# A two-layer cross-attention kernel: step tables for eight kinds of items instead of three, and result halves stored one by one

### What does this kernel compute?

```python
def layer(query, key_value, Wq, bq, Wk, bk, Wv, bv, Wo, bo, gamma, beta):
    Q = split_heads(query @ Wq.T + bq)
    K = split_heads(key_value @ Wk.T + bk)
    V = split_heads(key_value @ Wv.T + bv)
    scores = einsum('bhqd,bhkd->bhqk', Q, K) / sqrt(32)
    ctx = merge_heads(einsum('bhqk,bhkd->bhqd', softmax(scores), V))
    x = query + ctx @ Wo.T + bo
    return layernorm(x) * gamma + beta
x = layer(x, ctx_1024, ...L0...)
x = layer(x, ctx_1024, ...L1...)
```

### Which lines change?

Each table gets 32 rows, four slots for each of eight kinds of items, and a list that says which kind an item is of. Steps that a kind of item doesn't have are left out of its rows. The order changes in nearly every row, on all five engines; no step's instructions change. In `store_result` the wait is moved into the loop, so that each half is stored when that half is ready; before, both waited for the second.

```diff
+PHASES = [0, 1, 2, 2, 2, 2, 2, 3, 4, 5, 6, 6, 6, 6, 6, 6, 7]
 PE_STEPS = table(
...
-    "X0 V0 M1 X1 Y9 X2 S0 Y10 V1 Y11 X3 S1 Y0 X4 Y1 X5 S2 K0 S3 K1 M0 Y2 Y3 X6 X7 S4 Y4 Q T0 X8 Y5 Y6 X9 S5 T1 V2 S6 X10 Y7 X11 Y8 S7",
-    "V0 X0 V1 M1 X1 Y9 Y10 S0 Y11 X2 X3 Y0 S1 K0 X4 S2 Y1 X5 Y2 X6 S3 Q M0 K1 Y3 S4 X7 Y4 Y5 X8 S5 X9 V2 S6 X10 X11 Y6 Y7 S7 Y8",
...
+    "X0 V0 M1 X1 Y9 X2 Y10 Y11 S0 X3 V1 X4 S1 Y0 Y1 Y2 S2 K0 S3 X5 K1 X6 M0 Q Y3 X7 S4 T0 Y4 X8 Y5 S5 V2 X9 X10 Y6 S6 Y7 X11 T1 Y8 S7",
+    "V0 Y9 X0 M1 V1 X1 S0 X2 Y10 Y11 X3 S1 K0 S2 X4 Y0 Y1 X5 Y2 S3 X6 Q Y3 M0 X7 K1 S4 X8 Y4 X9 Y5 S5 V2 X10 S6 X11 Y6 Y7 Y8 S7",
...
+    "V0 M1 X0 X1 Y9 S0 Y10 X2 Y11 X3 S1 Y0 V1 S2 X4 K0 Y1 X5 S3 K1 X6 M0 Y2 Y3 X7 Y4 S4 X8 T0 Q S5 T1 X9 Y5 V2 S6 Y6 Y7 X10 Y8 S7 X11",
+    "Y9 V0 M1 X0 V1 X1 Y10 X2 S0 Y11 X3 K0 S1 Y0 X4 Y1 X5 S2 Q X6 Y2 S3 K1 Y3 M0 X7 Y4 S4 X8 Y5 Y6 X9 S5 V2 S6 Y7 Y8 X10 X11 S7",
...
@@ class Item @@
         def at(self, g):
 
-            return g + UNITS * (1 - self.first + self.tail)
+            return g + UNITS * PHASES[self.lo]
...
             def store_result(it, count):
 
-                sp.wait_ge(out_ready, count)
                 dst = out[it.i - 2 - B] if it.lo > B + 1 else x1[it.i - 2]
                 for t in range(2):
+                    sp.wait_ge(out_ready, count - 1 + t)
                     sp.dma_start(dst[t * QH:(t + 1) * QH, :], y_sb[0:QH, t, :]).then_inc(out_stored, 16)
```

### What did one profiled run look like?

How to read it: one execution, slowest core, us unless ns; L and a number is a source line. 1 busy time by engine, 2 the same in 40 slices (tenths; PEclk the granted TensorE clock), 3 DMA queues, 4 the chain that set the end, 5 groups by cost and what they waited for, 6 DMA issues and landing times.

```text
span 1495.4 us, 31387 instructions
## 1 busy us (share of the span) xinstructions
PE 1441.6 (96%) x10944; PEld 1378.8 (92%) x10944; DVE 973.5 (65%) x1457; ACT 1074.5 (72%) x2354; POOL 1053.5 (70%) x936
## 2 busy tenths in 40 slices
PE   6999999999999999999999999999999999999995
PEld 5899999999999999999999999999999999999983
DVE  4466666767657576676866657666676757657564
ACT  3577777777767777777777777777777777777763
POOL 2477776768677676777767768677777767777663
PEclk9799999999999999999999999999999999999997
DMA  6557646655656646657557566556557457555532
GB/s 181 100 120 124 151 101 119 141 94 139 119 119 128 109 115 121 146 128 154 111 128 156 128 137 134 92 135 110 127 105 132 102 98 156 99 117 132 103 64 56
DMA packets 141323, 180.65 MB, mean 121 GB/s; under 512 B 43240, under 2 KB 96616, under 8 KB 141168
## 3 DMA queue, kind: packets, MB, share of 16 engines
q1 hardware_dynamic: 141168, 178.64, 57.9%
HBM read 56.64 MB, written 11.24 MB: 45 GB/s over the span
## 4 chain that ended last, share of the span: by engine, by line
PE 39%; DMA 4%; SPq 3%; ACT 2%; DVE 1%; issue 1%; POOL 1%; DVEq 0%; POOLq 0%; ACTq 0%
PE proj L545 7%; PE proj L547 7%; PE proj L546 7%; PE sc L648 5%; PE pv L663 5%; PE pv L664 4%; DMA q_stack<-stage_hi 3%; PE sc L626 3%; PE sc L627 2%; SPq L455 2%; SPq L457 1%; POOL e_lo L998 1%; DMA sums<-pv_sb 1%; ACT e_hi L793 1%; ACT e_ring L796 1%
## 5 line engine op out<-in xcount | busy, mean ns | idle before, releaser
L998 POOL TENSOR_TENSOR e_lo<-e_ring,e_hi 125x448 fp32r<-125x448 f32 x756 | 902.6, 1211 | 345.7 <-ACT e_ring L796 276.5
L865 DVE TENSOR_REDUCE row_max<-sc 112x1 fp32r<-112x752 f32 x512 | 479.8, 937 | 359.0 <-PE sc L627 357.3
L793 ACT ACTIVATE e_hi<-sc 125x448 fp32r<-125x448 f32 x768 | 420.9, 548 | 151.9 <-PE pv L664 92.0
L796 ACT ACTIVATE e_ring<-sc 125x448 f32<-125x448 f32 x768 | 424.3, 552 | 1.0 <-DVE e_lo L919 1.0
L663 PE MATMUL pv<-e_hi,v_sb 125*65 125x224 f32 x1536 | 352.4, 267 | 9.5 <-POOL e_lo L998 8.4
L664 PE MATMUL pv<-e_lo,v_sb 125*65 125x224 f32 x1536 | 350.3, 266 | 0.0
L648 PE MATMUL sc<-q_stack,k_stack 128*125 128x224 f32 x1536 | 281.5, 277 | 1.1 <-ACT e_ring L796 0.5
L648 PEld LDWEIGHTS sc<-q_stack,k_stack 128*125 128x125 f32 x1536 | 233.5, 188 | 7.1 <-ACT e_ring L796 4.6
L545 PE MATMUL proj<-w_hi,c_hi 128*125 128x256 f32 x768 | 222.1, 289 | 9.3 <-DVE w_lo L855 6.7
L663 PEld LDWEIGHTS pv<-e_hi,v_sb 125*65 125x65 f32 x1536 | 210.1, 137 | 16.3 <-issue 13.8
L547 PE MATMUL proj<-w_lo,c_hi 128*125 128x256 f32 x768 | 217.5, 283 | 0.0
(11 more groups left out here) (80 smaller groups left out, 2200.7 us busy)
## 6 DMA issues: line engine op xcount, KB each, us to landing
k_stack<-stage_hi SPq DMA_DIRECT2D x256, 187.5 KB, 4.4
k_stack<-stage_lo SPq DMA_DIRECT2D x128, 187.5 KB, 4.9
raw<-in_ctx_t SPq DMA_DIRECT2D x62, 375.0 KB, 4.1
q_stack<-stage_hi SPq DMA_DIRECT2D x256, 56.0 KB, 4.3
pv_wide<-pv_sb SPq DMA_DIRECT2D x128, 112.0 KB, 2.6
raw<-in_w_pieces SPq DMA_DIRECT2D x28, 256.0 KB, 3.1
q_stack<-stage_lo SPq DMA_DIRECT2D x128, 56.0 KB, 4.1
pv_wide<-inverse SPq DMA_DIRECT2D x64, 112.0 KB, 2.5
```

Of the source, the lines that this page charges most:

```text
L793: nc.scalar.activation(e_hi[:, c % 4, :], src, ACT.Exp, scale=SCALE).then_inc(e_hi_act, 1)
L796: nc.scalar.activation(e_ring[0:KEYS, c % 3, :], src, ACT.Exp, scale=SCALE).then_inc(exp_done, 1)
L865: nc.vector.tensor_reduce(row_max[0:QH, j // 2, qt, j % 2:j % 2 + 1], sc[0:QH, 0:2, 0:SPAN], AX.XY, ALU.max).then_inc(max_done, 1)
L998: nc.gpsimd.tensor_tensor(e_lo[:, c % 4, :], e_ring[0:KEYS, c % 3, :], f32(e_hi[:, c % 4, :]), ALU.subtract).then_inc(e_lo_pool, 1)
```

### What were the times without the change?

| what | value |
|---|---|
| median of three | 1498.66 us |
| the profiled execution, its own time | 1497.14 us |
| its span in the profile | 1495.4 us |
| TensorE matmuls, busy | 1441.6 us (96%), 10944 of them |
| ScalarE, busy | 1074.5 us (72%) |
| GpSimd, busy | 1053.5 us (70%) |
| VectorE, busy | 973.5 us (65%) |
| TensorE waits by the profile, largest | low halves of exponentials from GpSimd, 8.4 us in 22 waits |

### What was predicted before the run?

Between start and drain the kernel was taken as bound by TensorE, with only its waits removable: 1498.66 - 6 (waits in the middle) - 0.6 (one store issue), about 1492 us, with a range of 1484 to 1501 us.

### Faster or slower?

Run time stayed within half a per cent, down by 0.37%.

| | before | after |
|---|---|---|
| median, 17 runs each | 1499.14 us | 1493.33 us |
| range | 1496.55 to 1501.63 | 1488.20 to 1497.93 |
| profiled execution, its own time | 1497.14 us | 1491.56 us |
| its span | 1495.4 us | 1489.8 us |
| TensorE matmuls, busy | 1441.6 us | 1437.8 us |

The ratio is 0.9963 (95% interval 0.9953 to 0.9973): faster by 0.37%, 5.5 us. The runs of after spread over 10 us, so single profiles have to be read with care.

The account below looks back on a forecast made before the run.

Parts of the forecast that it names:

- the 6 us of the middle: Around the change of layers and one earlier stretch: new orders take about 6 us net of TensorE's waits.
- four stretches of the middle: Three stretches within 595 to 865 us and one at 415 to 505: 8.3 us idle, of which 7.2 us can go.
- The waits named there: In the middle: 3.1 us for row maxima, 1.9 us for GpSimd's low halves of exponentials; asking later can cover them.
- The other side's mechanism: Fifteen-odd full items: new orders each bring one or two new waits, middle uncured, near 1506 us; slower by over 0.2%: 0.18.
- Storing the halves singly: At the end: first store issued while the second half is being finished; one issue of about 0.6 us leaves.
- The start and most of the drain are chains of transfers that stay: At both ends of the kernel: transfer chains stay; only one store issue of about 0.6 us leaves the end.

### Why was the prediction right in the number and wrong in the place?

**The outcome and its cause.** The kernel became faster by 0.37% (1499.14 to 1493.33 us); a second comparison of the whole change gave 0.9981 of the time before (interval 0.9965 to 0.9997), so 2.8 us instead of 5.5. The gain is at the two ends of the kernel: with the new orders for the first two items, the last item and the last round alone, and the halves stored singly, it took 0.9974 of the time before (0.9959 to 0.9989); with the new orders for the thirteen items between alone it took 1.0006 (0.9992 to 1.0021). The profiles agree. Read at equal amounts of TensorE's work, the first 5% takes 99.8 us with the new orders there and 101.1 with the old, the last 5% 97.5 against 100.2, and the 90% between 1294.6 against 1294.0 (means of three to six profiles each).

**The number.** 1492 us was forecast, with 1484 to 1501; 1493.33 was measured. That it came so close is luck: the 6 us of the middle did not come, and gains at the ends, for which the sum had 0.6 us, stood in their place.

**The step that failed** is the largest term: four stretches of the middle hold 7.2 us of TensorE's waits that better orders can take, about 6 us net. The waits named there went much as forecast, from 6.92 to 2.63 us of idle time between 595 and 865 us, the wait for row maxima from 3.1 to 0.2 us. But they did not become time. The stretch behind them, 865 to 955 us, went from 0.45 to 2.57 us of idle time, 1.6 us of it one new wait for a row maximum. Over 595 to 955 us TensorE idles 6.6 us on average in six profiles with the old orders and 5.3 us in four with the new, so 1.3 us is left of what was taken; and with the new orders for items 7 to 9 alone the kernel took 0.9998 of the time before (0.9987 to 1.0009). I had cut the sum where the bad stretches ended, and so did not ask where a wait that is taken away comes back.

**The other side's mechanism** (all full items get new orders that bring small waits of their own) exists, at a smaller size. From the last row maximum of one item's first slot to that of the next, a calm item of layer 0 took 293.33 to 382.57, 89.2 us, before, and 293.04 to 383.00, 90.0 us, after. The old order in turn loses more in the next item (382.57 to 474.56, 92.0 us, against 90.0 after). Both differences come back in the averages of the other profiles, and they about cancel: with the new orders for the twelve ordinary items alone the kernel took 0.9989 (0.9977 to 1.0000). The 1506 us given for this side doesn't follow from its own terms, either: fifteen items with one wait of 1 us each would have ended near 1513.7 us, and 1506 is half a wait for each.

**Storing the halves singly: right, and of the size forecast.** 0.6 us was forecast, one issue. From the start of finishing the last result to the end of the span it is 5.07 us before and 4.44 us after, and the first store is issued 0.78 us after that start instead of 1.44. The same 0.78 stands in all five profiles that store the halves singly, and the same 1.44 in the six that don't.

**"The start and most of the drain are chains of transfers that stay": wrong for the drain, open for the start, and the sum had no term for either.** With the new orders for the last item and the last round, the last 5% of TensorE's work takes 2.7 us less, the 0.6 us of the stores among them. One transfer of that chain became shorter: before, SyncE issued the 448 KB load of the residual ahead of the 3.5 KB transfer of the sums, on which everything behind waits, and from the issue of that small one to the next issue took 2.63 us; one unit earlier in the same trace, with no such load ahead, it took 1.37 us. The new order issues the load 11.9 us ahead of the small transfer, and the step takes 1.37 us. All profiles repeat this: 2.35 to 2.63 us in the six with the old order of the drain, 1.37 or 1.38 in the five with the new. The Trainium skill, "DMA: Bandwidth & Descriptors", section "Two DMAs through the same engine are not ordered", says that descriptors of one queue on one DMA engine start in order; the trace agrees in so far as the small transfer behind the large one landed later (2.61 us against 1.36 on the chain that ended last).

But these 1.26 us are not simply a part of the 2.7. Behind the last unit's first transfers 2.5 us are saved in all: 1.26 there, 0.7 because the last projection ran at the full clock, and 0.6 by the stores. Those first transfers, though, come 13.82 us behind those of the unit before, against 11.48 with the old order, so that from the unit before's transfers to the end of the span it is 34.0 us before and 33.8 after. Most of the 2.7 us lies ahead of them: from 95% of the work to that point it is 66.3 us before and 63.5 after. Which wait went there is not shown.

At the start the new orders change how long TensorE runs at its lower clock. Over all runs the mean granted clock was 0.9934 with both ends new (0.9934 again for the whole change, 0.9927 the second time), 0.9921 with only the first item new and 0.9927 with the first two, and 0.9899 to 0.9910 before. In the profiles, 17.1 us at half clock in the first 60 us goes with 79.9 to 80.2 us to a fixed point of the work, 10.2 us with the old orders with 78.2 and 78.3, and 6.8 us, seen only with the new ones, with 76.9. One profile doesn't fit: with only the first item new it had 10.2 us and took 80.5.

**What stays open** is how the gain of the ends divides. The first two items' orders alone measured 0.9998 (0.9986 to 1.0011), the last item's and the drain's alone 0.9992 (0.9980 to 1.0003): smaller together than the 0.9974 of both, though within the intervals. That the higher clock at the start is what makes the start faster is read from profiles, not isolated by a run; the clock was not held or lowered by itself, and the two kernels in which only the start was new had the higher clock, while the intervals of their times held 1. Nor did a run move the load of the residual alone, or store the halves singly with the old orders. And of the 5.5 us of the first comparison the ends account for 3.9 and the middle for none; the rest lies within the intervals and has no cause here.

### What carries over to other kernels?

Where the bottleneck engine is 99% busy in the middle, look for the last 0.3% at the ends too: what the engine waits for in the drain, and which large transfer that nobody needs yet stands ahead of a small one on the chain. When a step of that chain gets shorter, see whether the chain now also starts later. When a wait is taken away, compare a stretch long enough that it could come back in, and not the idle time where it stood. And with runs that spread over 10 us, one profile's lead of 3 us at the start may be chance: compare several profiles at equal work before a cause is named.

### What did the runs show of the hardware?

The same orders met different clocks. With the old orders of the first item, profiles had 17.1, 17.1, 17.1, 20.5, 10.2 and 10.2 us at half clock in the first 60 us; with the new ones 6.8, 6.8, 6.8, 10.2 and 17.1. The Trainium skill, "TensorE: Matmul & The Clock Gate", section "What's actually happening", says that the number of a kernel's first matmuls that run at the lower clock varies from run to run. These profiles agree that it varies, but their stretches at the lower clock come later, between 14 and 60 us, behind matmuls at the full clock. In the 17 runs of the whole change the time fell by 1.6 us for each 0.001 of mean clock (a line through the runs; correlation -0.84), which is about the time lost itself: 0.001 of 1490 us is 1.5 us. In four sets of runs of before, 93 in all, with clocks from 0.988 to 0.993, less of the spread went with it (correlations -0.16, -0.33, -0.10 and -0.59).

The lower clock also reached the end of the chain: the last output projection ran at 1.2 GHz before and at 2.4 GHz after. Two of its matmuls in order of time (start us, us), before and then after:

```profile
1482.86 0.77 PE L545 MATMUL proj<-w_hi,a_hi 128*112 128x512 f32 x1 [5.76 <-DVE a_lo L911]
1483.43 0.63 PE L546 MATMUL proj<-w_hi,a_lo 128*112 128x512 f32 x1
```
```profile
1478.58 0.48 PE L646 MATMUL proj<-w_hi,a_hi 128*112 128x512 f32 x1 [2.83 <-DVE a_lo L1012]
1478.90 0.39 PE L647 MATMUL proj<-w_hi,a_lo 128*112 128x512 f32 x1
```

TensorE had waited 5.76 us ahead of it before and 2.83 us after. All six profiles with the old order of the drain had waits of 5.5 to 6.1 us and the lower clock; the five with the new one had 2.7 to 2.8 us, and four of them the full clock. The fifth, with new rows at the ends only, ran this projection at the lower clock behind a wait of 2.70 us, so the shorter wait alone doesn't decide it. At the lower clock it was 1.73 us from the projection's start to the first addition of the residual, whichever the order; at the full clock it was 1.05.
